# Second attention layer of a two-layer block: a new order of each row's work on four engines

## The edit

No instruction is added or removed. In the second layer every engine's loop body is put into a new order, with the pipeline cut at other places. On TensorE one turn of the loop now holds: both score runs of row m, then the second pair of transposes of row m - 1 alternating with the q and k projections of row m + 1, both mix runs of row m - 1, then the first pair of transposes of row m alternating with the v projection of row m + 1 and the output projection of row m - 1. On VectorE the residual of row m - 2 opens the turn and all eight minima of row m follow in one block; the two reciprocals, the copies and the low parts follow in the order in which TensorE delivers. ScalarE and GpSimd are ordered to match. In the diff, long removed stretches, which stand in the kernel above, are cut.

```diff
--- before.py
+++ after.py
@@ -385,26 +385,31 @@
             power(1)
 
             def body1(m):
-                for s in range(HP):
-                    if s == 0 and (m + 2).exists:
...
-                                                   ALU.mult, ALU.mult).then_inc(norm_done[1], 1)
+                far = m + 2
+
+                def norms(r, g):
+                    wait(pool, inv_done[1], r.times(HP, g + 1))
+                    apart(pool, pool_passed)
+                    for a in range(2):
+                        for ib in range(TB):
+                            w = prob1[:, r.base % 2, g, a, ib, ib * (TOK - WIN):ib * (TOK - WIN) + WIN]
+                            pool.tensor_scalar(w, w, row_inv1[:, r.base % 2, g, a, ib:ib + 1], 1.0,
+                                               ALU.mult, ALU.mult).then_inc(norm_done[1], 1)
+
+                if m.exists:
+                    norms(m, 0)
+                if far.exists:
+
+                    wait(pool, x_in[1][far.base % XSLOTS], far.times(16, 16, of=XSLOTS))
+                    wait(pool, src_done[1], far.times(1, -1))
+                    apart(pool, pool_passed)
+                    for cb in range(CB):
+                        ins = pool.tensor_scalar(g_sb[:, far.base % 2, cb], x_sb[:, far.base % XSLOTS, cb],
+                                                 gn_scale[1][:, cb:cb + 1], gn_shift[1][:, cb:cb + 1],
+                                                 ALU.mult, ALU.add)
+                    ins.then_inc(g_done[1], 1)
+                if m.exists:
+                    norms(m, 1)
 
             over_rows(pool, 2, 0, body1)
 
@@ -570,7 +575,8 @@
             pe.wait_ge(prob1_clear, 1)
 
             def body1(m):
-                last, nxt, far = m + -1, m + 1, m + 2
+                last, nxt = m + -1, m + 1
+                x = src[:, nxt.base % 2]
 
                 def scores(r, g):
                     wait(pe, q_done[1], r.times(HP, HP))
@@ -588,17 +594,17 @@
                                 if ib == TB - 1 and n == len(PRODUCTS) - 1:
                                     ins.then_inc(score_done[1], 1)
 
-                def turns(g, a):
-                    wait(pe, norm_done[1], m.times(4 * HP, 4 * g + 2 * (a + 1)))
+                def turns(r, g, a):
+                    wait(pe, norm_done[1], r.times(4 * HP, 4 * g + 2 * (a + 1)))
                     if a == 0:
-                        wait(pe, turn_done[1][1], m.times(HP, g))
+                        wait(pe, turn_done[1][1], r.times(HP, g))
                     else:
-                        wait(pe, turn_done[1][0], m.times(HP, g + 1))
+                        wait(pe, turn_done[1][0], r.times(HP, g + 1))
 
 
                     apart(pe, pe_passed)
                     for n, (jb, ib) in enumerate(((1, 0), (1, 1), (0, 0), (0, 1))):
-                        ins = pe.transpose(turn[:, n * P:(n + 1) * P], prob1[:, m.base % 2, g, a, ib, jb * P:(jb + 1) * P],
+                        ins = pe.transpose(turn[:, n * P:(n + 1) * P], prob1[:, r.base % 2, g, a, ib, jb * P:(jb + 1) * P],
                                            ident[:])
                     ins.then_inc(turn_ps[1][a], 1)
 
@@ -616,38 +622,39 @@
                                             skip_group_check=True)
                     ins.then_inc(mix_ps[1], 1)
 
-                for s in range(HP):
-                    if m.exists:
...
-                        turns(s, 1)
+                if m.exists:
+                    scores(m, 0)
+                    scores(m, 1)
+                if last.exists:
+                    turns(last, 1, 0)
+                if nxt.exists:
+                    wait(pe, src_done[1], nxt.times(1, 1))
+                    wait(pe, v_done[1], m.times(1, 1))
+                    project(work[:, 0], w1, 0, x).then_inc(q_ps[1], 1)
+                if last.exists:
+                    turns(last, 1, 1)
+                if nxt.exists:
+                    wait(pe, y_done[1], m.times(CB, -CB))
+                    project(work[:, 1], w1, CH, x).then_inc(k_ps[1], 1)
+                if last.exists:
+                    mixes(last, 0)
+                    mixes(last, 1)
+                if m.exists:
+                    turns(m, 0, 0)
+                if nxt.exists:
+                    wait(pe, q_done[1], nxt.times(HP, HP))
+                    project_tokens(work[:, 0], w1, 2 * CH, x).then_inc(v_ps[1], 1)
+                if m.exists:
+                    turns(m, 0, 1)
+                if last.exists:
+                    wait(pe, att_done[1], last.times(1, 1))
                     if nxt.exists:
-                        scores(nxt, s)
-                    if s == 0 and last.exists:
...
-            over_rows(pe, 2, 1, body1)
+                        wait(pe, k_done[1], nxt.times(HP, HP))
+                    else:
+                        wait(pe, y_done[1], m.times(CB, -CB))
+                    project(work[:, 1], wf1, 0, att).then_inc(y_ps[1], 1)
+
+            over_rows(pe, 1, 1, body1)
 
 
         @block.scalar
@@ -740,38 +747,47 @@
             over_rows(act, 2, 1, body0)
 
             def body1(m):
-                last, nxt, far = m + -1, m + 1, m + 2
-                def exps(a, s):
+                last, nxt = m + -1, m + 1
+
+                def exps(g, a):
                     for ib in range(TB):
-                        w = prob1[:, nxt.base % 2, s, a, ib, ib * (TOK - WIN):ib * (TOK - WIN) + WIN]
-                        wait(act, min_done[1], nxt.times(4 * HP, 4 * s + 2 * a + ib + 1))
...
-            over_rows(act, 2, 1, body1)
+                        w = prob1[:, m.base % 2, g, a, ib, ib * (TOK - WIN):ib * (TOK - WIN) + WIN]
+                        wait(act, min_done[1], m.times(4 * HP, 4 * g + 2 * a + ib + 1))
+                        act.activation(w, w, ACT.Exp, bias=row_min1[:, m.base % 2, g, a, ib:ib + 1], scale=-1.0,
+                                       accum_out=row_sum1[:, m.base % 2, g, a, ib:ib + 1]).then_inc(exp_done[1], 1)
+
+                def turn_copy(r, g):
+                    wait(act, turn_ps[1][0], r.times(HP, g + 1))
+                    wait(act, mix_ps[1], r.times(HP, g + 1 - HP))
+                    act.copy(probT1[:, g, 0], turn[:, SPAN]).then_inc(turn_done[1][0], 1)
+
+                if m.exists:
+                    exps(0, 0)
+                if last.exists:
+                    turn_copy(last, 1)
+                if m.exists:
+                    exps(0, 1)
+                if nxt.exists:
+                    wait(act, q_ps[1], nxt.times(1, 1))
+                    for hp in range(HP):
+                        act.activation(nqT[:, nxt.base % 2, HIGH, hp], work[:, 0, hp], ACT.Identity,
+                                       bias=b_q1[:, hp:hp + 1]).then_inc(q_high[1], 1)
+                if m.exists:
+                    exps(1, 0)
+                if nxt.exists:
+                    wait(act, k_ps[1], nxt.times(1, 1))
+                    for hp in range(HP):
+                        act.activation(kT[:, nxt.base % 2, HIGH, hp], work[:, 1, hp], ACT.Identity,
+                                       bias=vec1_sb[:, 1, hp:hp + 1]).then_inc(k_high[1], 1)
+                if last.exists:
+                    wait(act, mix_ps[1], last.times(HP, HP))
+                    wait(act, y_ps[1], last.times(1, 0))
+                    act.copy(att[:, HIGH], mix[:]).then_inc(att_high[1], 1)
+                if m.exists:
+                    turn_copy(m, 0)
+                    exps(1, 1)
+
+            over_rows(act, 1, 1, body1)
 
 
         @block.vector
@@ -962,58 +978,65 @@
             def body1(m):
                 last, nxt, far = m + -1, m + 1, m + 2
 
-                def mins(a, s):
-                    wait(dve, score_done[1], nxt.times(2 * HP, 2 * s + a + 1))
...
-                def low(r, to, at, bias, done):
+                def mins(g):
+                    for a in range(2):
+                        wait(dve, score_done[1], m.times(2 * HP, 2 * g + a + 1))
+                        wait(dve, turn_ps[1][a], m.times(HP, g + 1 - 2 * HP))
+                        apart(dve, dve_passed)
+                        for ib in range(TB):
+                            j0 = ib * (TOK - WIN)
+                            dve.tensor_tensor_reduce(prob1[:, m.base % 2, g, a, ib, j0:j0 + WIN],
+                                                     score[:, 2 * g + a, ib, 0:WIN], band[:, ib], 1.0, 3.0e38,
+                                                     ALU.add, ALU.min, row_min1[:, m.base % 2, g, a, ib:ib + 1]
+                                                     ).then_inc(min_done[1], 1)
+
+                def inverse(g):
+                    wait(dve, exp_done[1], m.times(4 * HP, 4 * (g + 1)))
+                    dve.reciprocal(row_inv1[:, m.base % 2, g], row_sum1[:, m.base % 2, g]).then_inc(inv_done[1], 1)
+
+                def turn_copy(r, g):
+                    wait(dve, turn_ps[1][1], r.times(HP, g + 1))
```

(89 more changed lines are left out.)

## What the kernel has to compute

```python
def _L1_conv_ref(x, w_in, b_in, w_out, b_out, band):     # band = 16
    ...
    x2 = x.reshape(B * T, F, C)                          # 128 rows, F = C = 256
    qkv = x2 @ w_in.T + b_in
    q, k, v = jnp.split(qkv, 3, axis=-1)                 # 4 heads of 64
    ...
    scores = jnp.einsum('bhid,bhjd->bhij', q, k) / jnp.sqrt(jnp.asarray(D, x.dtype))
    keep = jnp.abs(i - j) <= band
    scores = jnp.where(keep, scores, -jnp.inf)
    attn = jax.nn.softmax(scores, axis=-1)
    out = jnp.einsum('bhij,bhjd->bhid', attn, v)
    ...
    y = out @ w_out.T + b_out
...
x = x + _L1_conv_ref(_gn(x), L1_conv_w_in, L1_conv_b_in, L1_conv_w_out, L1_conv_b_out, 16)
```

## Where the time went without the edit

| | |
|---|---|
| median of 3 runs | 3881.66 us (3876.53 to 3882.25) |
| the profiled execution | 3882.37 us, span 3880.5 us |
| TensorE busy (matmul) | 3584.0 us, 92% |
| VectorE busy | 3097.5 us, 80% |
| ScalarE busy | 2583.5 us, 67% |
| GpSimd busy | 1994.2 us, 51% |
| mean granted TensorE clock | 0.973 of full speed |

### Its profile

How to read it: one execution, slowest core, us unless ns; L and a number is a source line. 1 busy time by engine, 2 the same in 40 slices (tenths; PEclk the granted TensorE clock), 3 DMA queues, 4 the chain that set the end, 5 groups by cost and what they waited for, 6 DMA issues and landing times.

```text
span 3880.5 us, 120998 instructions
## 1 busy us (share of the span) xinstructions
PE 3584.0 (92%) x36234; PEld 3025.6 (78%) x36234; DVE 3097.5 (80%) x11357; ACT 2583.5 (67%) x8615; POOL 1994.2 (51%) x3722
## 2 busy tenths in 40 slices
PE   4579999999999999999999997999999999999998
PEld 1167778778877787878877876888888888888887
DVE  4479999999999999999999996666667676666666
ACT  1158888888888888888888884555555555555554
POOL 0056666666666666666766663333333333333333
PEclk7589999999999999999999998999999999999999
DMA  9911111111111111111111110111111111111111
GB/s 366 350 44 50 48 42 49 49 49 42 47 49 49 46 43 49 49 49 41 49 49 49 45 44 31 44 43 49 43 49 43 49 43 49 43 49 45 47 47 41
DMA packets 189031, 238.40 MB, mean 61 GB/s; under 512 B 11824, under 2 KB 176176, under 8 KB 184752
## 3 DMA queue, kind: packets, MB, share of 16 engines
q1 hardware_dynamic: 184368, 204.17, 16.6%
q10 hardware_dynamic: 4608, 33.56, 2.3%
HBM read 170.57 MB, written 67.11 MB: 61 GB/s over the span
## 4 chain that ended last, share of the span: by engine, by line
PE 48%; DVE 18%; issue 13%; POOL 10%; ACT 5%; DMA 3%; DVEq 1%; ACTq 0%; POOLq 0%; SPq 0%
PE work L453 22%; PE work L462 5%; POOL prob L354 5%; PE turn L493 5%; PE turn L601 5%; PE mix L614 5%; ACT prob L686 4%; PE score L480 3%; DMA x_chunk<-xT 3%; PE score L584 3%; DVE att L999 2%; DVE kT L920 2%; POOL g_tok L368 2%; POOL g_tok L365 2%; DVE att L905 2%
## 5 line engine op out<-in xcount | busy, mean ns | idle before, releaser
L354 POOL TENSOR_SCALAR prob<-prob,row_inv 128x256 f32<-128x256 f32 x2048 | 1049.2, 530 | 681.0 <-DVE row_inv L874 668.4
L453 PE MATMUL work<-src,w 128*128 128x256 f32 x7680 | 1075.8, 289 | 40.1 <-DVE y_sb L856 29.9
L453 PEld LDWEIGHTS work<-src,w 128*128 128x128 f32 x7680 | 946.6, 189 | 161.8 <-issue 84.5
L686 ACT ACTIVATE prob<-prob,row_min 128x256 f32<-128x256 f32 x2048 | 1022.9, 504 | 38.9 <-DVE row_min L868 38.9
L868 DVE CUSTOM_DVE_ANT_0 prob<-score,neg_bias 128x256 f32<-128x256 f32 x2048 | 752.9, 419 | 112.2 <-PE score L480 101.5
L406 POOL TENSOR_SCALAR prob<-prob,row_inv 128x160 f32<-128x160 f32 x1024 | 387.8, 397 | 668.6 <-DVE row_inv L992 668.6
L748 ACT ACTIVATE prob<-prob,row_min 128x160 f32<-128x160 f32 x1024 | 426.5, 418 | 437.8 <-DVE row_min L971 437.8
L493 PE MATMUL turn<-ident,prob 128*128 128x128 f32 x4096 | 626.3, 275 | 35.4 <-DVE probT L879 29.9
L692 ACT COPY probT<-turn 128x512 f32<-128x512 f32 x512 | 299.4, 585 | 349.5 <-PE turn L493 349.5
L493 PEld LDWEIGHTS turn<-ident,prob 128*128 128x128 f32 x4096 | 462.7, 141 | 78.5 <-POOL prob L354 47.8
L453 PE MATMUL work<-att,wf 128*128 128x256 f32 x3072 | 433.4, 291 | 19.1 <-DVE att L999 2.3
(11 more groups left out here) (86 smaller groups left out, 5316.1 us busy)
## 6 DMA issues: line engine op xcount, KB each, us to landing
pair_chunk<-pairT ACTq DMA_DIRECT2D x32, 1024.0 KB, 7.5
x_chunk<-xT SPq DMA_DIRECT2D x32, 1024.0 KB, 8.0
x_sb<-xT SPq DMA_DIRECT2D x128, 256.0 KB, 3.4
x_tok<-x_nat SPq DMA_DIRECT2D x128, 256.0 KB, 3.4
x1T<-y_sb SPq DMA_DIRECT2D x128, 256.0 KB, 2.2
x_sb<-x1T SPq DMA_DIRECT2D x128, 256.0 KB, 2.9
outT<-y_sb SPq DMA_DIRECT2D x128, 256.0 KB, 2.2
prob<-w_d SPq DMA_DIRECT2D x1, 1024.0 KB, 8.4
```

The source lines that it names most:

```text
L354: pool.tensor_scalar(prob[:, h, ib], prob[:, h, ib], row_inv[:, h, ib:ib + 1], 1.0, ALU.mult, ALU.mult).then_inc(norm_done[0], 1)
L453: ins = pe.matmul(out[:, cb], w[:, of_w, kb, cols + cb * P:cols + (cb + 1) * P], x[:, of_x, kb], start=n == 0, stop=n == len(terms) - 1)
L686: act.activation(prob[:, h, ib], prob[:, h, ib], ACT.Exp, bias=row_min[:, h, ib:ib + 1], scale=-1.0, accum_out=row_sum[:, h, ib:ib + 1]).t ...
```

## A guess before measuring

The prediction took TensorE to bound the second layer and only the output projection's wait, 128 x 0.19 = 24 us, to go: 3881.7 - 24 = 3857.7, put at 3858 us, between 3843 and 3893.

## Measured

Change in run time: -3.3%.

The changed kernel takes 3757.6 us (median of 4 runs, 3752.59 to 3762.47) against 3881.95 us for the kernel before, timed beside it: a ratio of 0.9674, with a 95% interval of 0.9662 to 0.9687. That is 124 us or 3.3% faster, some five times the predicted 24 us, and outside the predicted range. The profiled execution has a span of 3750.7 us.

The account below looks back on a forecast made before the run.

Parts of the forecast that it names:

- the bounding engine: Second layer, steady rows: TensorE bounds, its matmuls busy 395.93 us of 400, VectorE 277.35 us, the others less.
- the one wait: Output projection waits for VectorE's low part of the attention: 0.19 us a row, 24 us to be won.
- new waits: New order of the second layer: none expected; tightest handovers (transpose copies, minima, exponentials) leave TensorE an estimated 0.3 to 0.8 us.
- filling and draining: Start and end of the pipeline: should change by a few microseconds at most.
- the cost of the groups: TensorE's groups cost about the same in any order; 0.1 us a row allowed either way, 13 us.
- the premise that only time in which TensorE stands still can be won: TensorE, second layer: no instruction is removed, so only its standstill can be won; one such place shows, 0.19 us a row.
- The stated way to a slower kernel: VectorE held at a reciprocal, transposes' copy late, mixes or second transposes wait some 0.4 us a row: 3907 us; slower, chance 0.20.

## Review

### Why the prediction was wrong

The prediction held that the time would fall by 24 us, to 3858 us. It fell by 124 us, to 3757.6 us. The direction held, and so did the steps on the bounding engine, on the one wait, on new waits and on filling and draining. The step on the cost of the groups failed, and with it the premise that only time in which TensorE stands still can be won; that step carried most of the gain.

**The main cause.** Score matmuls use half of the array's rows, mix matmuls half of its columns, transposes and projections all of it. In the old order a row of the second layer changes between these shapes 8 times, in the new order 4 times. Between groups of one shape, the next group's first weight load starts 0.02 to 0.11 us ahead of its first matmul, under the matmuls in flight; at a change of shape it starts only with it, after a pause. In the kernel before, loads stood still for 0.17 us ahead of every score and mix run, and for 0.22 us at the change from a mix run back to a projection. Over a steady row all pauses of the loads came to 1.48 us before and 0.57 us after. With one mix run of the new kernel moved, so that the shape changed 5 or 6 times a row instead of 4, with the same instructions and no listed wait for another engine, the kernel took 14 us and 44 us more (3774.7 and 3804.19 us, against 3760 us for the new kernel on that chip). Letting the old kernel's score matmuls use all 128 rows, with its order untouched, took the step from transposes to scores from 0.53 to 0.35 us, while the step from transposes to mixes, which still changed shape, stayed at 0.53 us. Of the 0.97 us won in each of 128 rows, 0.18 us is the wait named below. The other 0.79 us is what is left by subtraction, and by these runs it goes to four shape changes fewer, 0.2 us for each on average. They are not of one price: in the two kernels with a moved mix run the fifth change cost 0.12 us a row and the sixth 0.24 us. The Trainium skill, page "TensorEngine Tiling (Array Packing)", section "Tiling Modes", says that a change of tiling mode drains TensorE. The traces agree, with the pauses of 0.17 and 0.22 us.

**"TensorE bounds the second layer."** Right. It was busy 395.93 us of 400 before and 400.00 us after. But the prediction went on to say that the change can win only the time in which TensorE stands still, and that doesn't follow. In the same 400 us it went from 3656 matmuls to 4006, at the same granted clock of 1.00. The Trainium skill, page "Perfetto Trace Analysis", section "Identifying the Most-Contended Engine", warns of this: matmul busy share is a poor measure of headroom, and the busy share of the weight loads a better one. The trace agrees: the loads were busy 348.16 us of the 400 before and 378.17 us after.

**"The output projection waits 0.19 us a row for VectorE's low part, 24 us in all."** Right in place and size. Moving just that VectorE instruction ahead of its neighbour in the old kernel took 0.18 us off each row and 21 us off the kernel (ratio 0.9948, 0.9931 to 0.9965).

**"The groups cost about the same in any order, to 0.1 us a row."** This is the step that failed. The prediction allowed 0.1 us a row, 13 us, either way; they cost 0.79 us a row less, 101 of the 124 us. The evidence was in the trace of before: over 600 us of steady rows, its view of waits lists 17.9 us of idle ahead of mix loads, 17.6 us ahead of score loads and twice 11.9 us ahead of projection loads, all put down to "issue", that is, to no engine. Their sum, 59.3 us over some 53 rows, is 1.1 us a row, and four times the 14.4 us of the one wait in that view that names an engine. The prediction took the 0.83 us of an undisturbed score run as its price. Two score runs joined take 1.50 us, 0.16 us less than two of 0.83 us, and two mix runs joined 1.24 us, 0.15 us less than two apart. A group of four transposes takes 0.35 to 0.42 us ahead of a projection, not 0.53 us.

**"No new wait comes; the tightest handovers keep 0.3 to 0.8 us."** Right. In the steady rows after, TensorE's matmuls are busy without a gap and no wait of its loads for another engine is listed. VectorE's copy of the transposes, for one, starts at 3005.43 us, takes 0.49 us and ends 0.77 us ahead of the mix run at 3006.69 us. The stated way to a slower kernel was that VectorE waits at a reciprocal for ScalarE and its copy comes late. VectorE does wait there, for 0.4 us a row, but the copy is in time.

**"Filling and draining change by a few microseconds at most."** Right: 128 x 0.97 = 124 us is the difference of the medians, and the spans of the two profiled executions differ by 6 us more than that.

### What to carry to other kernels

When TensorE is nearly always busy, look at the weight loads: idle of PEld (the profile's name for the loads) put down to "issue", at loads whose tile differs in shape from the group ahead, was time that a new order could win here, and it was four times the wait that named an engine. The view of waits leaves out pauses under about 0.15 us, so compare the loads' whole idle time, 1.48 us a row before and 0.57 us after, and not its lines alone. Order groups so that those of one shape stand together (here both score runs, both mix runs), and count shape changes for each turn of the loop; one cost 0.12 to 0.24 us here. Price a group by the start-to-start time with the neighbours that it will have, not with those that it has now.

### What was not expected of the hardware

When the old kernel's score matmuls used all 128 rows of the array, a run of 12 of them of 160 columns took 1.39 us, 0.116 us each, nearly as long as the projections' 1.47 us for 12 matmuls of 256 columns; on half the rows the same 12 took 0.83 us. So in full-array groups with a new weight for every matmul, 96 columns fewer bought 0.007 us. The loads of that run, 12 in 1.42 us, keep the pace of the matmuls, which suggests that the loads set it; no run here varied the load alone.
